# A graph layer on one core: the residual rows summed by transfers with add, rows normalised in place, two relu buffers

**Profile.** One profiled execution on the slowest core, in us unless ns is written; L12 is line 12 of the kernel. 1 busy time (PEld: TensorE's weight loads), 2 busy tenths in 40 slices (PEclk: granted clock), 3 DMA queues, 4 the chain that ended last, 5 costly groups with the idle time before them and its releaser, 6 DMA issues. The chain is left out here.

```text
span 2180.6 us, 28876 instructions
## 1 busy us (share of the span) xinstructions
PE 1911.1 (88%) x10101; PEld 1030.8 (47%) x10101; DVE 1472.4 (68%) x2442; ACT 662.2 (30%) x932; POOL 768.8 (35%) x870
## 2 busy tenths in 40 slices
PE   6545889887959999999999999999998998989898
PEld 5223445544535555454554455454544444545444
DVE  5774587724357777777686877777685767585842
ACT  3242132213232332425142433424231323223230
POOL 1544323263644242423333242434323242323210
PEclk9977899998979999999999999999999999999999
DMA  5111101022202021111212021211113131212100
GB/s 204 58 38 42 67 1 58 8 51 6 71 10 85 19 93 40 62 56 46 69 38 83 24 91 35 69 55 48 69 48 112 28 97 31 88 31 88 38 21 29
DMA packets 74679, 120.14 MB, mean 55 GB/s; under 512 B 25246, under 2 KB 59211, under 8 KB 74619
## 3 DMA queue, kind: packets, MB, share of 16 engines
q0 software_dynamic: 15680, 70.13, 10.3%
q1 hardware_dynamic: 58939, 49.23, 7.9%
HBM read 73.15 MB, written 46.88 MB: 55 GB/s over the span
## 5 line engine op out<-in xcount | busy, mean ns | idle before, releaser
L697 PE MATMUL pa<-w2c,ops_all 128*128 128x384 f16 x960 | 333.4, 347 | 108.4 <-DVE base L1079 99.4
L698 PE MATMUL pa<-w2c,ops_all 128*128 128x384 f16 x960 | 332.1, 346 | 0.0
L699 PE MATMUL pa<-w2c,ops_all 128*128 128x384 f16 x960 | 331.6, 345 | 0.0
L401 POOL TENSOR_TENSOR xin<-xin,hrow 128x768 f32<-128x768 f32 x80 | 154.1, 1945 | 360.4 <-ACT hrow L763 360.3
L1054 DVE TENSOR_TENSOR ops_all<-hid,ops_all 128x500 f16<-128x500 f32 x120 | 85.1, 709 | 275.0 <-ACT ops_all L794 275.0
L672 PE MATMUL ps<-xth,w1h 128*128 128x500 f16 x720 | 270.2, 375 | 0.5 <-ACT hid L790 0.5
L674 PE MATMUL ps<-xth,w1l 128*128 128x500 f16 x720 | 269.0, 374 | 0.0
L673 PE MATMUL ps<-xtl,w1h 128*128 128x500 f16 x720 | 268.9, 373 | 0.0
L405 POOL TENSOR_TENSOR base<-xin,b2row 128x768 f32<-128x768 f32 x80 | 151.7, 1897 | 241.2 <-DMA out_dram<-base,idx_s 240.9
L1066 DVE TENSOR_TENSOR ops_all<-hid,ops_all 128x1000 f16<-128x1000 f32 x120 | 155.2, 1294 | 95.6 <-ACT ops_all L799 90.9
L799 ACT ACTIVATE ops_all<-hid 128x1000 f16<-128x1000 f32 x120 | 124.3, 1036 | 287.4 <-DVE hid L1062 287.4
(11 more groups left out here) (242 smaller groups left out, 3769.9 us busy)
## 6 DMA issues: line engine op xcount, KB each, us to landing
sums_scratch<-ebuf SPq DMA_DIRECT2D x30, 250.0 KB, 3.5
agg_scratch<-ebuf SPq DMA_DIRECT2D x30, 250.0 KB, 2.3
ebuf<-agg_scratch SPq DMA_DIRECT2D x30, 250.0 KB, 4.5
ebuf<-sums_scratch SPq DMA_DIRECT2D x30, 250.0 KB, 5.0
w2c<-L_gnn_W_dram SPq DMA_DIRECT2D x6, 768.0 KB, 7.9
ops_all<-L_gnn_W_dram SPq DMA_DIRECT2D x3, 1536.0 KB, 20.0
ebuf<-L_gnn_W_dram SPq DMA_DIRECT2D x12, 384.0 KB, 3.5
out_dram<-base,idx_s POOLq DMA_INDIRECT x80, 3.7
```

The lines of the kernel that those rows point to most:

```text
L401: pool.tensor_tensor(xin[:, t, :], xin[:, t, :], hrow[:, t % 2, :], ALU.add).then_inc(res_ready, 1)
L697: pe.matmul(o[:, 0:HALF], rows_h, w2c[:, 0, weights, m, :], start=(begins and m == 0), stop=False, skip_group_check=True)
L698: pe.matmul(o[:, 0:HALF], rows_h, w2c[:, 1, weights, m, :], start=False, stop=False, skip_group_check=True)
L699: mm = pe.matmul(o[:, 0:HALF], rows_l, w2c[:, 0, weights, m, :], start=False, stop=(m == MH - 1), skip_group_check=True)
```

**Timings so far.**

- time, median of 3 runs: 2174.12 us (2173.53 to 2174.6)
- profiled execution, its own time: 2182.27 us
- span of the profile: 2180.6 us
- PE busy: 1911.1 us, 88%
- DVE busy: 1472.4 us, 68%
- POOL (GpSimd) busy: 768.8 us, 35%
- ACT busy: 662.2 us, 30%
- DMA moved: 120.14 MB, mean 55 GB/s
- granted TensorE clock, mean: 0.946

**Task.**

```python
h = jnp.maximum(_layernorm(x, axis=-1), 0.0)     # x: 10000 x 768, f32; no affine part
# 2500 edges (src, dst), sorted by dst; H = 1536
msg = jax.nn.relu(h[src]) + 1e-7
alpha = segment_softmax(msg * t, dst, N)
agg = jax.ops.segment_sum(msg * alpha, dst, num_segments=N)
z = (agg + h) @ W1 + b1
z = (z - bn_mean) * jax.lax.rsqrt(bn_var + 1e-5) * bn_gamma + bn_beta
z = jax.nn.relu(z) @ W2 + b2
return x + h + z
```

**Patch.** The residual start of `base` is no longer computed by GpSimd. Each tile of `base` is filled by three transfers: b2, the same for all partitions, from SP (`bias_rows`); then the rows of x by an indirect transfer with add (`add_x`); then the normalised rows from SBUF by a transfer with add (`add_h`). ScalarE normalises `xin` in place, so `hrow` is left to the edges and the early waits on it go. The next gather waits for the last add and for the transposes. The tiles move in pairs. `hid` has two buffers, by block parity. `b2row` goes, and three constants share a buffer with `cutp`. Statistics are taken in blocks 1, 2, 4, 5 in place of 0 to 3, and normalisation of the first two tiles in blocks 3 and 4 in place of 2 and 3.

```diff
-        hid = sb("hid", [P, 2, 2, PW], f32)
-        b2row = sb("b2row", [P, D], f32)
+        hid = sb("hid", [P, 2, 2, 2, PW], f32)
...
+    STAT_STEP = (1, 2, 4, 5)
...
+            def bias_rows(g, tiles=range(T)):
+                for t in tiles:
+                    wait(sp, rows_out[t], 16 * (g + 1))
+                    sp.dma_start(base[:, t, :], b2.partition_broadcast(P)).then_inc(b2_in[t], 16)
+            sp.wait_ge(abs_used, KC)
+            bias_rows(-1)
...
             def agg_put(e):
...
+                    if i == THIRDS - 1:
+                        bias_rows(e + EDGE0 + 1)
                     wait(sp, sums_ready, THIRDS * e + i + 1)
...
             with sp.Fori(TAIL + 1, NG) as q:
                 agg_get(q)
+                bias_rows(q - 1)
...
-            def residual(q, t):
+            def add_x(q, t, index):
+                wait_turn(pool, b2_in[t], 16 * (q + 1), pool_turn)
+                pool.indirect_dma_start(base[:, t, :], None, x, bass.IndirectOffsetOnAxis(ap=index, axis=0),
+                                        bounds_check=bound, oob_is_err=False, compute_op=ALU.add).then_inc(x_added[t], 16)
+            def add_h(q, t):
+                wait_turn(pool, x_added[t], 16 * (q + 1), pool_turn)
                 wait_turn(pool, h_ready, T * q + t + 1, pool_turn)
-                pool.tensor_tensor(xin[:, t, :], xin[:, t, :], hrow[:, t % 2, :], ALU.add).then_inc(res_ready, 1)
-            def keep_base(q, t):
-                wait_turn(pool, res_ready, T * q + t + 1, pool_turn)
-                pool.tensor_tensor(base[:, t, :], xin[:, t, :], b2row[:, :], ALU.add).then_inc(base_ready, 1)
+                pool.dma_start(base[:, t, :], xin[:, t, :], accum_op=ALU.add).then_inc(base_in[t], 16)
+            def next_rows(q, t, index):
+                wait_turn(pool, base_in[t], 16 * q, pool_turn)
+                wait_turn(pool, tr_done, KC * (q - 1) + KH * (t // 2 + 1), pool_turn)
+                gather(q, t, index)
...
             def rows_move(g, more, beside=None):
-                for t in range(T):
-                    if beside is not None and t == 2:
+                for u in range(2):
+                    if beside is not None and u == 1:
                         beside()
...
+                    for t in (2 * u, 2 * u + 1):
+                        wait_turn(pool, fin_step, SLOTS * g + TILE_DONE[t] + 1, pool_turn)
+                        pool.indirect_dma_start(out, bass.IndirectOffsetOnAxis(ap=idx_s[:, t:t + 1], axis=0), base[:, t, :],
+                                                None, bounds_check=bound, oob_is_err=False).then_inc(rows_out[t], 16)
                     if more >= 1:
-                        wait_turn(pool, rows_out[t], 16 * (g + 1), pool_turn)
-                        keep_base(g + 1, t)
+                        for t in (2 * u, 2 * u + 1):
+                            add_x(g + 1, t, idx_x[:, t:t + 1])
+                        for t in (2 * u, 2 * u + 1):
+                            add_h(g + 1, t)
                     if more >= 2:
-                        wait_turn(pool, base_ready, T * (g + 1) + t + 1, pool_turn)
-                        gather(g + 2, t, idx_g[:, t:t + 1])
+                        for t in (2 * u, 2 * u + 1):
+                            next_rows(g + 2, t, idx_g[:, t:t + 1])
...
-            def norm_rows(q, t, edges):
+            def norm_rows(q, t):
                 wait(act, ln_step, 4 * (T * q + t + 1))
-                wait(act, tr_done, KC * q + KH * (t // 2))
-                wait(act, res_ready, T * q + t - 1)
-                if edges is not None and t < 2:
-                    wait(act, e_tr_done, KH * edges)
-                act.activation(hrow[:, t % 2, :], xin[:, t, :], ACT.Relu, scale=ln[:, t, 0:1], bias=ln[:, t, 1:2]).then_inc(h_ready, 1)
+                act.activation(xin[:, t, :], xin[:, t, :], ACT.Relu, scale=ln[:, t, 0:1], bias=ln[:, t, 1:2]).then_inc(h_ready, 1)
...
-                    wait(act, op_ready, MH * g + i)
-                    act.activation(hid[:, half, :, :].rearrange("p r (q n) -> p r q n", q=2),
+                    wait(act, op_ready, MH * g + i - 1)
+                    act.activation(hid[:, i % 2, half, :, :].rearrange("p r (q n) -> p r q n", q=2),
...
                 if not same_tile:
-                    wait(dve, base_ready, T * g + 2 * q + t + 1)
+                    wait(dve, base_in[2 * q + t], 16 * (g + 1))
...
-                    if nxt and i < T:
-                        statistics(g + 1, i, xin, bnraw, mv, rows_in, bn_raw, mv_ready, T)
+                    if nxt and i in STAT_STEP:
+                        statistics(g + 1, STAT_STEP.index(i), xin, bnraw, mv, rows_in, bn_raw, mv_ready, T)
```

More of the change, by code:

```diff
@@ L99, in gnn_layer @@
         xth, xtl = sb("xth", [P, KC, GW], f16), sb("xtl", [P, KC, GW], f16)
-        hid = sb("hid", [P, 2, 2, PW], f32)
-        b2row = sb("b2row", [P, D], f32)
+        hid = sb("hid", [P, 2, 2, 2, PW], f32)
         ebuf = sb("ebuf", [P, 4 * D], f32)
-        cutp = sb("cutp", [P, PW + 1], f32)
+        cutp = sb("cutp", [P, 2 * P], f32)
         carry = sb("carry", [P, 3, KC], f32)
@@ L108, in gnn_layer @@
         ones16 = sb("ones16", [P, P], bf16)
-        before = sb("before", [P, P], f32)
-        tie = sb("tie", [P, P], f32)
         part0 = sb("part0", [P, 1], f32)
@@ L115, in gnn_layer @@
         src_g = sb("src_g", [P, ET], i32)
-        idx_g, idx_s, idx_e = sb("idx_g", [P, T], i32), sb("idx_s", [P, T], i32), sb("idx_e", [P, 2], i32)
+        idx_g, idx_x, idx_s, idx_e = sb("idx_g", [P, T], i32), sb("idx_x", [P, T], i32), sb("idx_s", [P, T], i32), sb("idx_e", [P, 2], i32)
         edge_i = sb("edge_i", [P, 2, ET], i32)
@@ L173, in gnn_layer @@
         next_i = ebuf[:, 3002:3042].bitcast(i32).rearrange("p (i j) -> p i j", i=2)
+        tie, before = cutp[:, 0:P], cutp[:, P:2 * P]
         dst_f = place[:, 1, :]
@@ L189, in gnn_layer @@
         pq, pc = pb("pq"), pb("pc")
-        in_edges, in_dstrow, in_vecs, in_b2, in_t = map(sem, ("in_edges", "in_dstrow", "in_vecs", "in_b2", "in_t"))
+        in_edges, in_dstrow, in_vecs, in_t = map(sem, ("in_edges", "in_dstrow", "in_vecs", "in_t"))
         in_w1 = [sem(f"in_w1_{c}") for c in range(KC)]
@@ L216, in gnn_layer @@
         idx_ready, bn_raw, mv_ready, ln_step = sem("idx_ready"), sem("bn_raw"), sem("mv_ready"), sem("ln_step")
-        h_ready, res_ready, base_ready = sem("h_ready"), sem("res_ready"), sem("base_ready")
+        h_ready = sem("h_ready")
+        b2_in, x_added, base_in = ([sem(f"{name}_{t}") for t in range(T)] for name in ("b2_in", "x_added", "base_in"))
         tr_done, sum_done, xh_ready, xl_ready = sem("tr_done"), sem("sum_done"), sem("xh_ready"), sem("xl_ready")
@@ L271, in _ @@
                 sp.dma_start(wst1[:, c, :], W1[P * c:P * (c + 1), :]).then_inc(in_w1[c], 16)
-            sp.dma_start(b2row[:, :], b2.partition_broadcast(P)).then_inc(in_b2, 16)
             sp.dma_start(tcol[:, :], t_in.partition_broadcast(P)).then_inc(in_t, 16)
@@ L288, in _ @@
                 sp.dma_start(dst_row, dst[GW * i:GW * (i + 1)].partition_broadcast(R)).then_inc(in_dstrow, 16)
+            bias_rows(0)
+            bias_rows(1)
             sp.wait_ge(rest_ready, 1)
@@ L296, in _ @@
             sp.dma_start(cut_dram[E:E + R].rearrange("(p o) -> p o", o=1), far_col[0:R, :]).then_inc(cut_put, 16)
+            bias_rows(2)
             sp.wait_ge(edges_put, 16 * ET)
@@ L310, in _ @@
             sp.wait_ge(cut_put, 48)
+            bias_rows(EDGE0)
+            sp.wait_ge(order_done, 1)
             def agg_put(e):
                 wait(sp, sums_out, 16 * THIRDS * e)
-                sp.dma_start(cutp[:, :], cut_dram[bass.ds(PW * e, PW + 1)].partition_broadcast(P)).then_inc(cut_in, 16)
+                sp.dma_start(cutp[:, 0:PW + 1], cut_dram[bass.ds(PW * e, PW + 1)].partition_broadcast(P)).then_inc(cut_in, 16)
                 for i in range(THIRDS):
                     two, at = slice(2 * i, 2 * i + 2), bass.ds(PW * e, PW)
+                    if i == THIRDS - 1:
+                        bias_rows(e + EDGE0 + 1)
                     wait(sp, sums_ready, THIRDS * e + i + 1)
@@ L342, in _ @@
             agg_get(TAIL)
+            bias_rows(TAIL - 1)
             with sp.Fori(TAIL + 1, NG) as q:
                 agg_get(q)
+                bias_rows(q - 1)
         @block.gpsimd
@@ L413, in rows_next, with indices @@
                     norm_tile(q, t, mv, ln, mv_ready, ln_step, T)
[L414 to L425, removed]
+            def indices(g, more=2):
+                ins = pool.tensor_copy(idx_s[:, :], perm_s[:, bass.ds(T * g, T)])
+                if more >= 1:
+                    ins = pool.tensor_copy(idx_x[:, :], perm_g[:, bass.ds(T * (g + 1), T)])
+                if more >= 2:
+                    ins = pool.tensor_copy(idx_g[:, :], perm_g[:, bass.ds(T * (g + 2), T)])
+                ins.then_inc(idx_ready, 1)
+                wait_turn(pool, idx_ready, g + 1, pool_turn)
```

(61 more changed lines are left out.)

**Effect.** New time over old: 1.0036, so close to no change.

The changed kernel took 2182.51 us (median of 12 runs, 2176.71 to 2186.87) against 2174.36 us beside it: ratio 1.0036, 95% interval 1.0027 to 1.0045. It is slower by 8 us, clear of the noise though well inside 2%; 2118 us was forecast.

What follows compares the result with a forecast made beforehand. TensorE was taken to set the pace, with VectorE making it wait, partly held up by GpSimd sums. 55 + 13 + 8 - 20 = 56 us gained gave 2118 us, 8 in 10 between 2060 and 2200.

Steps and rivals of the forecast that it cites:

- The direction: Whole kernel: faster, to 2118 us; chances 0.72 faster, 0.06 the same, 0.22 slower.
- the term for the edge rows: Edge rows normalised only after the first pair's chain, some 2 us late in ten groups: 20 us against the change.
- The chain itself: A pair's scatter, bias, x, relu row and next gather in series: about 20 us, 28 with the issues.
- The rest of the sum: Gains apart from the edge rows: 55 us of finish waits, 13 in the opening, 8 for the second relu buffer.
- The sort: Second relu buffer lets ScalarE run one block ahead while the sort holds VectorE: 8 of 50.0 us relu waits gained.
- Finish waits: TensorE's waits for VectorE finishes, where a group's last two residual sums fall at its first slots: 55 of 99.4 us gained.
- Opening and relu buffer: Eight sums go in the opening, 1.6 us each, 13 us gained; the second relu buffer gains 8 us.
- The sums' hold on VectorE: GpSimd residual sums running beside VectorE's scans hold VectorE up by about 1.6 us per sum.
- The rival named for slower: Adds twice as long as plain transfers: VectorE waits about 8 us in 18 groups, about 2300 us; slower overall 0.22.

Runs made afterwards that it cites:

- two more moves: Changed kernel with edge scales ahead, first-pair bias ahead in the third group, one next-rows scale ahead of the second pair's last gathers: 2083.01 us, ratio 0.9559.

**Why the prediction was wrong.**

**The direction.** Faster by 56 us was forecast, and it came out 8 us slower (ratio 1.0036): inside the stated range of 2060 to 2200 us, but on the wrong side. The main cause is the order of work on GpSimd. GpSimd waits in order, and the chain that replaced its sums (output scatter, bias, x with add, relu row with add, next gather) holds it, in an edge group, for about 27 us at the first pair of tiles and 22 at the second. Small work on which TensorE depends stood behind the first chain: the layer-norm scales of the edge rows. TensorE waited 76.3 us for them in ten groups, 4.0 us before. With nothing changed but those scales worked out between the x adds and the relu-row adds, the kernel took 2109.16 us, 0.9676 of the kernel before, while the change as it was stood at 1.0036.

**The step that failed** is the term for the edge rows. The prediction saw this delay and took it as some 2 us in ten groups, 20 us against the change. The chain itself was priced about right: 28 us with the issues were forecast and 27 measured. What was not worked out is how much longer that is than what stood there before: GpSimd took 17 us from a group's first scatter to the edge scales before the change, 27 to 28.5 us after it in nine of the ten groups. So the scales began 10.4 to 12.0 us behind VectorE's last finish of the group, and not 1.3 to 2.1. TensorE waited 7.8 to 9.3 us for them in nine groups, and the lower clock behind each wait came on top: eight edge groups of the changed kernel took 811.0 us, of which TensorE was busy 744.2 (93 a group, mean granted clock 0.95), where in the runs with the scales moved a group without a wait took 90.4 us, all busy, at 1.00. That is some 11 us a group. Moving the scales alone won back 76 us over the ten groups, since about 15 us came back as waits for a finish.

**Why the chain is long.** A gather of x with add took 5.9 us to land and 1.70 us to issue, against 3.9 and 1.10 us for a plain one in the same kernel. In one edge group (946 to 974 us) the first x issue waited 8.10 us for the bias; some 3 to 4 us of this, estimated from the 3.1 us that a scatter takes to land, is SP's own order: it first had a store of that group's messages to issue, at 953.53 us, and sent the bias at 954.04.

**The rest of the sum.** Without the term for the edge rows the sum promised 76 us (55 for finish waits, 13 in the opening, 8 for the relu buffer); with the scales moved the change gained about 70. That nearness is in part luck. The edge groups gave 59 us, the second and third groups 14, which the sum did not name, and the first 13, while the fourth lost 11 and the tail 3.

**The sort.** 8 us were to be gained from the second relu buffer while VectorE is held up. The relu waits did fall, from 50.0 to 4.0 us, but that is not the buffer's doing: with a single one put back they were 7.8 us. TensorE now stood earlier, at the transposes of the next rows, 30.6 us in the fourth group and 20.6 in the fifth, and the fourth group grew from 117.0 to 127.7 us. In the fourth it was again GpSimd's order: the scatters of the sort and the next scales stood behind the chain. With the scatters issued ahead of the adds the fourth group took 109.4 us and the kernel 0.9964 of before. That SP held the bias back there was a wrong lead: with the bias issued earlier the group took 129.3 us.

**Finish waits.** The finish waits of TensorE fell by 45.8 us, 55 were forecast. But only 38 of the 99.4 us stood in the edge groups; 42 stood in the tail, 13 in the first group and 6 in the second and third. In the edge groups they went to nothing in the changed kernel, where TensorE already stood waiting for the edge rows; with the scales moved 16 us were back, and with two more moves none. In the tail 36 us stayed. There VectorE itself waits for the load of the softmax sums of the second half (one tail group before, 1786 to 1888 us, then after):

```profile
PE pa L697 <- DVE base L1079: 8.7, 2, 7.2
DVE ebuf L1021 <- DMA ebuf<-sums_scratch: 4.6, 1, 4.6
```
```profile
PE pa L704 <- DVE base L1082: 7.4, 2, 6.0
DVE ebuf L1024 <- DMA ebuf<-sums_scratch: 4.5, 1, 4.5
```

Five tail groups took 514.1 us before and 516.8 after, and no move of GpSimd's work changed them (516.1 at best).

**Opening and relu buffer.** The first group gained 10.7 us, where 13 were forecast for eight sums; with a single relu buffer put back half of that gain was gone (156.4 us, 150.8 with two, 161.5 before), so it is not the sums' alone. The second relu buffer was worth more than the 8 us given to it: with a single one the kernel took 1.0113 of before, 17 us more than the changed kernel.

**The sums' hold on VectorE** is real: 1.6 us a sum were forecast, and VectorE's busy time in an edge group fell from 74 to 62 us, 1.5 us for each of eight sums. But freed VectorE time is not time of the kernel. When 20 sums were put back, 14 of them in the second and third groups, these took 91.9 and 91.7 us, as without, though VectorE was busy 4.9 us longer; the old sums had held it about twice as much. What the sums alone cost in the edge groups, apart from the second relu buffer, was not isolated.

**The rival named for slower** (transfers with add so slow that VectorE waits for the next rows, 2300 us) did not happen: the profile lists no wait of VectorE for rows. It had the chain right and the victim wrong, which was the work behind the chain on GpSimd. Traffic is no cause in the edge groups either: 214.14 MB were moved instead of 120.14, and with three moves of order together (2083.01 us) nine of them took 90.4 us each, with TensorE never idle.

**What to carry to other kernels.**

When an engine's arithmetic is replaced by transfers that it issues, count its waits and not its busy time: GpSimd went from 768.8 to 664.9 us busy and became the cause of the longest new waits. List what stands behind each new wait in that engine's order, and put the small work that others need ahead of it; here that was 78 us for one moved call. When a chain gets longer, price the work behind it by the difference to what stood there before (27 us against 17 here). A gain in one wait is safe only when it is known what else holds that group, as the tail shows.

**What the runs showed of the hardware.**

A GpSimd sum of two SBUF tensors holds up some VectorE instructions and not others. Timelines of POOL and DVE of the kernel before, in two places:

```profile
289.69 3.89 POOL L401 TENSOR_TENSOR xin<-xin,hrow 128x768 f32<-128x768 f32 x2
...
289.88 2.02 DVE L1057 TENSOR_TENSOR hid<-hid 128x250 f32<-128x250 f32 x1
291.83 2.02 DVE L1058 TENSOR_TENSOR hid<-hid 128x250 f32<-128x250 f32 x1
293.77 0.41 DVE L1060 TENSOR_TENSOR hid<-hid 128x250 f32<-128x250 f32 x1
...
312.69 3.58 POOL L401 TENSOR_TENSOR xin<-xin,hrow 128x768 f32<-128x768 f32 x2 [19.12 <-ACT hrow L763]
...
314.05 0.62 DVE L1079 SCALAR_TENSOR_TENSOR base<-pa,scol,base 128x384 f32<-128x384 f32 x1
314.59 1.24 DVE L1138 TENSOR_SCALAR_CACHE_REDUCE ebuf<-ebuf,place 125x1000 bf16<-125x1000 int16 x1
```

With two tensors from SBUF, an addition and a subtraction (L1057 and L1058) take 2.02 us each in place of 0.41, about to the end of a sum. An addition that takes one operand from PSUM keeps its 0.62 us, and a comparison of one SBUF tensor with a column keeps its pace (1.24 us; 1.25 in the changed kernel, with no sum beside it). So the cost depends on what VectorE happens to be doing. The Trainium skill, SBUF — State Buffer, section "SBUF: two separate sides", says that a VectorE instruction with two SBUF inputs and a GpSimd one that reads SBUF exclude each other for the whole instruction; by that rule, the trace agrees, 2.02 against 0.41 us.

The Trainium skill, DMA: Bandwidth & Descriptors, section "SWDGE vs HWDGE vs iDMA", says that a transfer that accumulates can be issued by GpSimd alone. No run here tried another engine; if so, moving the adds themselves off GpSimd's order is not to be had, only moving the other work.

Beside many small writes the larger transfers landed later. In the third group SP writes lists of 4-byte elements for the sort. With the bias issued earlier the chain of the first pair ran beside them, and from 400 to 430 us the DMA queues showed:

```profile
DMA packets 3920, 3.16 MB, mean 105 GB/s; under 512 B 3025, under 2 KB 3025, under 8 KB 3919
...
base<-xin POOLq DMA_DIRECT2D x2, 384.0 KB, 11.7
...
base<-x_dram,idx_x POOLq DMA_INDIRECT x2, 8.4
```

The relu rows landed in 11.7 us and the x rows in 8.4, against medians of 4.0 and 5.9 us over the whole changed kernel. Some 3000 of the 3920 packets there were under 512 bytes. By what mechanism the one delays the other no run shows.
